# A new instruction order at the head and in the first attention of a two-layer transformer kernel

**Trace summary.** The page is one execution under the profiler, slowest core; times in us unless marked ns, Lnnn a source line. Parts: engine busy times, 40 slices in busy tenths (PEclk is TensorE's granted clock), DMA queues, the critical chain, the costliest instruction groups (busy, mean ns, idle before and its releaser), DMA issues.

```text
span 1038.7 us, 18888 instructions
## 1 busy us (share of the span) xinstructions
PE 706.3 (68%) x4843; PEld 420.3 (40%) x4896; DVE 717.4 (69%) x2378; ACT 577.7 (56%) x1691; POOL 435.4 (42%) x704
## 2 busy tenths in 40 slices
PE   2657666776676855777665757507927698999977
PEld 1324343333343433434333434307913344544555
DVE  6498988787889896898986987222647654545462
ACT  1367787676677775777774866201214465655621
POOL 5226555634544443435353354353165533332120
PEclk9788899898899898898997998657969799999989
DMA  2250100000000010010000010115411222122001
GB/s 64 71 155 25 40 23 24 17 28 23 13 27 22 12 38 12 14 29 21 14 30 21 22 41 21 41 33 135 132 45 32 75 77 79 65 71 70 22 2 40
DMA packets 46936, 44.75 MB, mean 43 GB/s; under 512 B 4748, under 2 KB 34444, under 8 KB 46872
## 3 DMA queue, kind: packets, MB, share of 16 engines
q1 hardware_dynamic: 44568, 37.74, 11.8%
q0 software_dynamic: 2304, 6.29, 2.1%
HBM read 33.01 MB, written 11.01 MB: 42 GB/s over the span
## 4 chain that ended last, share of the span: by engine, by line
DVE 26%; PE 26%; POOL 16%; issue 13%; ACT 10%; DMA 5%; SPq 2%; POOLq 1%; ACTq 0%; DVEq 0%
POOL drop L433 7%; ACT sign L654 6%; DVE rest L1268 4%; DVE top L1249 4%; DVE top L1263 4%; DMA ring<-parts_d 3%; DVE top L1274 3%; DVE top L1256 3%; PE ps L980 3%; PE ps L1015 3%; PE ps L983 2%; PE ps L968 2%; DVE xn_all L1220 2%; PE ps L1145 2%; PE ps L1154 2%
## 5 line engine op out<-in xcount | busy, mean ns | idle before, releaser
L654 ACT ACTIVATE sign<-s_sb,top 128x256 bf16<-128x256 f32 x512 | 253.0, 495 | 70.8 <-DVE top L1249 68.5
L433 POOL TENSOR_SCALAR drop<-s_sb,thr 128x256 bf16<-128x256 f32 x256 | 231.6, 924 | 120.3 <-DVE thr L1323 120.1
L948 PE MATMUL ps<-sign,far_b 128*128 128x512 bf16 x203 | 84.1, 414 | 118.6 <-ACT sign L654 95.4
L949 PE MATMUL ps<-ones_b,low_b 128*128 128x512 bf16 x256 | 106.9, 418 | 44.6 <-ACT sign L654 35.9
L1263 DVE MAX8 top<-ps 128x8 f32<-128x256 f32 x256 | 96.2, 416 | 45.9 <-PE ps L953 45.6
L1331 DVE TENSOR_REDUCE row_max<-ps 128x4 f32<-128x1024 f32 x64 | 78.3, 1224 | 59.2 <-PE ps L968 57.3
L1249 DVE MAX8 top<-s_sb 128x8 f32<-128x256 f32 x256 | 95.2, 412 | 17.3 <-ACT s_sb L664 17.2
L953 PE MATMUL ps<-ring 128*128 (+1 forms) x512 | 106.9, 293 | 0.0
L980 PE MATMUL ps<-pkT,sel 128*128 128x512 bf16 x256 | 106.3, 415 | 0.7 <-ACT e_sb L635 0.3
L983 PE MATMUL ps<-ring 128*128 (+1 forms) x512 | 106.8, 292 | 0.0
L948 PEld LDWEIGHTS ps<-sign,far_b 128*128 128x128 bf16 x256 | 25.2, 99 | 195.0 <-ACT sign L654 124.5
(11 more groups left out here) (154 smaller groups left out, 1285.3 us busy)
## 6 DMA issues: line engine op xcount, KB each, us to landing
ring<-parts_d SPq DMA_DIRECT2D x192, 48.0 KB
ring<-parts_d SPq DMA_DIRECT2D x64, 144.0 KB
parts_d<-hT SPq DMA_DIRECT2D x96, 64.0 KB, 2.6
ring<-in_w SPq DMA_DIRECT2D x16, 256.0 KB, 2.9
ring<-in_w POOLq DMA_DIRECT2D x16, 256.0 KB, 3.9
dispatched<-zero_rows SPq DMA_DIRECT2D x1, 1280.0 KB, 7.5
xg<-dispatched SPq DMA_DIRECT2D x4, 320.0 KB, 4.8
expert_out<-y_sb SPq DMA_DIRECT2D x16, 80.0 KB, 3.0
```

The lines of the kernel that those rows point to most:

```text
L433: ins = nc.gpsimd.tensor_scalar(drop[:, j, qt, :], s_sb[:, p, u, :], thr[:, p, u:u + 1], None, ALU.is_lt)
L654: ins = nc.scalar.activation(sign[:, r, j % 2, qt, :], s_sb[:, p, u, :], ACT.Sign, scale=-1.0, bias=top[:, p, u, 8 * r + 7:8 * r + 8], acc ...
L948: nc.tensor.matmul(out, far_b[:], sign[:, r, j % 2].rearrange("p q n -> p (q n)"), start=True, stop=False, skip_group_check=True)
```

**Old kernel.**

- time, median of 3: 1037.03 us (1034.45 to 1037.17)
- profiled execution, own time: 1040.49 us
- its span: 1038.7 us
- granted PE clock, mean: 0.878
- busy PE / DVE / ACT / POOL over the span: 706.3 / 717.4 / 577.7 / 435.4 us
- DVE busy, 400 to 500 us (first attention): 83.10 us of 100
- PE busy, same stretch: 66.72 us
- ACT busy, same stretch: 67.32 us
- POOL busy, same stretch: 42.37 us
- PE busy, 0 to 10, 10 to 20, 20 to 30, 30 to 40 us: 0.00, 3.65, 3.98, 6.86 us
- granted PE clock there: 1.00, 1.00, 0.88, 0.67

**Reference program.**

```python
x = L0_attn_x                                   # (8, 256, 128)
h = layernorm(x)
Q, K, V = heads(h @ Wq.T + bq), heads(h @ Wk.T + bk), heads(h @ Wv.T + bv)
scores = einsum('bhqd,bhkd->bhqk', Q, K) / sqrt(8)
thresh = top_k(scores, 27)[0][..., -1:]
scores = where(scores < thresh, -inf, scores)
x = x + merge(softmax(scores) @ V) @ Wo.T + bo
...                                             # experts, second attention, MLP
```

**Modification.** In the first attention POOL makes all four mask groups ahead of splitting the peaks. PE makes the turned scores before the first rebuild of a unit rather than after it, and turns the peaks at the last unit of an iteration rather than at the first; ACT saves them there too, and its exps come one unit later. At the head, POOL no longer clears `ring`; ACT clears the rows from 64 on, reading `zero_rows`. The roots (`rstd`) and row statistics are moved ahead of the splitting and of the copies of k and v, the copies of v are separated from those of k, and PE runs 16 products of `ones_b`, each 512 columns wide, whose result nothing reads.

```diff
@@ -343,7 +343,7 @@
                 for g in range(GROUPS):
                     load_stack(L, b * GROUPS + g)
 
-            sp.wait_ge(stack_zeroed[0], 1)
+            sp.wait_ge(stack_zeroed[0], 2)
             load_batch(0, 0)
             load_batch(0, 1)
             for dst, src in ((wqkvo[1][:], w5), (bqk[1][:], bqk1), (bv_b[1][:], bv1.partition_broadcast(P)),
@@ -470,13 +470,11 @@
                 def step(h, p):
                     s, k = back(h, p, 2), back(h, p, 1)
                     if live(s[0]):
-                        masks(*s, 0)
-                        masks(*s, 1)
+                        for j in range(JH):
+                            masks(*s, j)
                     if live(k[0]):
                         split_peaks(0, *k)
                     if live(s[0]):
-                        masks(*s, 2)
-                        masks(*s, 3)
                         stage_v(0, 2 * s[0] + s[1])
 
                 for it in range(FAR):
@@ -525,14 +523,13 @@
                     stage_v(1, it)
 
             rstd(0, 0)
-            nc.gpsimd.memset(ring[:], 0.0).then_inc(stack_zeroed[0], 1)
             rstd(0, 1)
+            rstd(0, 2)
             leave(0, 0, 0)
+            rstd(0, 3)
             leave(0, 0, 1)
-            rstd(0, 2)
             leave(0, 1, 0)
             leave(0, 1, 1)
-            rstd(0, 3)
             nc.gpsimd.memset(v_st[:], 0.0).then_inc(setup_done, 1)
             pool.wait_ge(setup_done, 3)
             pool.wait_ge(consts_in, 16 * 3)
@@ -667,7 +664,7 @@
                 def step(h, p):
                     k, v = back(h, p, 1), back(h, p, LAG + 1)
                     for j in range(JH):
-                        e, first_list, second_list = (unit_back(h, p, j, n) for n in (2 * JH + 1, 1, 2))
+                        e, first_list, second_list = (unit_back(h, p, j, n) for n in (2 * JH + 2, 1, 2))
                         if live(e[0]):
                             exps(0, *e[:2], (e[2],))
                         if live(first_list[0]):
@@ -676,10 +673,10 @@
                             signs(1, *second_list)
                         if live(h):
                             save_scores(h, p, j)
-                        if j == 0 and live(k[0]):
-                            save_pkT(0, *k)
                         if j == 2 and live(v[0]):
                             save_ot(0, 2 * v[0] + v[1])
+                        if j == 3 and live(k[0]):
+                            save_pkT(0, *k)
 
                 for it in range(FAR):
                     step(it // 2, it % 2)
@@ -745,21 +742,26 @@
 
             act.wait_ge(setup_done, 1)
             nc.scalar.activation(warm[:], neg_half[:, 0:1], ACT.Exp)
+            act.wait_ge(setup_dve, 2)
+            for half in range(2):
+                nc.scalar.activation(ring[STACK // 32 * 32:P, half, :].rearrange("p (r n) -> p r n", n=DM),
+                                     zero_rows[STACK // 32 * 32:P].unsqueeze(1).to_broadcast([P - STACK // 32 * 32, RING * HID // DM, DM]),
+                                     ACT.Copy).then_inc(stack_zeroed[0], 1)
             act.wait_ge(weights_in, 16 * 3)
             save_rowsT("qkv0", 0)
             save_q(0)
+            save_rowsT("qkv0", 1)
             part(0, 0, 0)
-            save_rowsT("qkv0", 1)
+            save_q(1)
             part(0, 0, 1)
+            save_rowsT("qkv0", 2)
             part(0, 0, 2)
-            save_q(1)
+            save_q(2)
             part(0, 1, 0)
-            save_rowsT("qkv0", 2)
+            save_rowsT("qkv0", 3)
             part(0, 1, 1)
-            save_q(2)
+            save_q(3)
             part(0, 1, 2)
-            save_rowsT("qkv0", 3)
-            save_q(3)
             attention0()
             save_rowsT("out0", CHUNKS - 1)
             save_rowsT("gates", CHUNKS - 1)
@@ -996,8 +998,8 @@
                 pe.wait_ge(pk_done[L], it + 1)
                 if since(h, p, 1):
                     pe.wait_ge(pkT_saved[L], it)
-                if since(h, p, LAG + 1):
-                    pe.wait_ge(ot_saved[L], it - LAG)
+                if since(h, p, LAG + L):
+                    pe.wait_ge(ot_saved[L], it - LAG + 1 - L)
                 for qt in range(KT):
                     mm = nc.tensor.matmul(ps_pkT[:, qt * P:(qt + 1) * P], pk[:, p, :, :, qt].rearrange("p a j -> p (a j)"), ident_b[:],
                                           start=True, stop=True)
@@ -1032,20 +1034,20 @@
                         if live(h):
                             scores0(h, p, j)
                         first_list, second_list = (unit_back(h, p, j, n) for n in (1, 2))
+                        if live(s[0]):
+                            turned_scores(0, *s, j)
                         if live(first_list[0]):
                             rebuild(0, *first_list)
-                        if live(s[0]):
-                            turned_scores(0, *s, j)
-                        if j == 0 and live(k[0]):
-                            turn_peaks(0, *k)
                         if j == 1 and live(t[0]):
                             turn_back(0, 2 * t[0] + t[1])
                         if live(second_list[0]):
                             rebuild(1, *second_list)
                         if j == 1 and live(v[0]):
                             if live(k[0]):
-                                pe.wait_ge(pkT_saved[0], 2 * k[0] + k[1] + 1)
+                                pe.wait_ge(pkT_saved[0], 2 * k[0] + k[1])
                             sum_values(0, *v)
+                        if j == 3 and live(k[0]):
+                            turn_peaks(0, *k)
 
                 for it in range(FAR):
                     step(it // 2, it % 2)
@@ -1101,6 +1103,10 @@
                 sum_values(1, ITERS // 2 - 1, 1)
                 turn_back(1, ITERS - 1)
 
+            pe.wait_ge(setup_dve, 1)
+            for i in range(16):
+                nc.tensor.matmul(ps[:, 7, :].rearrange("p (a n) -> p a n", n=P), ones_b[:], ones_b[:].unsqueeze(1).to_broadcast([P, JH, P]),
+                                 start=True, stop=True)
             pe.wait_ge(weights_in, 16 * 3)
             turn_rows("qkv0", 0)
             walk(IN0)
@@ -1228,10 +1234,9 @@
                     nc.vector.tensor_tensor(dst, v[:, t * P:(t + 1) * P].rearrange("p (g j d) -> p g j d", g=GROUPS, j=JH),
                                             bv_b[L][:].rearrange("p (g j d) -> p g j d", g=GROUPS, j=JH), ALU.add).then_inc(v_saved[L], 1)
 
-            def save_kv0(c):
+            def save_k0(c):
                 dve.wait_ge(proj_done[0], 3 * c + 2)
                 nc.vector.tensor_scalar(qk_all[:, 1, c * CT:(c + 1) * CT], ps_qkv0(c)[1], bqk[0][:, 1:2], None, ALU.add).then_inc(k_saved[0], 1)
-                save_v(0, c, 3 * c + 3)
 
             def save_kv1(c):
 
@@ -1426,35 +1431,39 @@
 
             nc.vector.memset(ones_b[:], 1.0).then_inc(setup_dve, 1)
             nc.vector.memset(zero_rows[:], 0.0).then_inc(setup_dve, 1)
+            dve.wait_ge(x_in[0], 16)
+            row_stats(0, 0)
             nc.vector.memset(sel[:], 0.0).then_inc(setup_dve, 1)
             nc.vector.memset(pkT[:], 0.0).then_inc(setup_dve, 1)
             nc.vector.memset(low_b[:], -OUT_OF_REACH / P).then_inc(setup_dve, 1)
-            dve.wait_ge(x_in[0], 16)
-            row_stats(0, 0)
-            for i in range(CANDS):
-                nc.vector.memset(need[:, i:i + 1], float(TOPU - i))
             normalize(0, 0)
             dve.wait_ge(x_in[1], 16)
             row_stats(0, 1)
+            for i in range(CANDS):
+                nc.vector.memset(need[:, i:i + 1], float(TOPU - i))
             normalize(0, 1)
+            dve.wait_ge(x_in[2], 16)
+            row_stats(0, 2)
             dve.wait_ge(weights_in, 16 * 3)
             dve.wait_ge(consts_in, 16 * 3)
             dve.wait_ge(setup_done, 2)
-            save_kv0(0)
-            dve.wait_ge(x_in[2], 16)
-            row_stats(0, 2)
+            save_k0(0)
             normalize(0, 2)
+            save_v(0, 0, 3)
             dve.wait_ge(x_in[3], 16)
             row_stats(0, 3)
-            save_kv0(1)
-            normalize(0, 3)
-            save_kv0(2)
             dve.wait_ge(setup_dve, 5)
             nc.vector.tensor_copy(sel[0:PEAKS], sel_f).then_inc(setup_dve, 1)
             nc.vector.tensor_copy(ident_b[:], ident[:]).then_inc(setup_dve, 1)
+            normalize(0, 3)
+            save_k0(1)
+            save_v(0, 1, 6)
             nc.vector.tensor_scalar(far_b[:], ident[:], OUT_OF_REACH, None, ALU.mult).then_inc(setup_dve, 1)
             nc.vector.tensor_scalar(neg_b[:], ident[:], -MASKED, None, ALU.mult).then_inc(setup_dve, 1)
-            save_kv0(3)
+            save_k0(2)
+            save_v(0, 2, 9)
+            save_k0(3)
+            save_v(0, 3, 12)
             attention0()
             dve.wait_ge(route_in, 16 * 4)
             nc.vector.tensor_copy(triu_b[:], triu[:]).then_inc(setup_dve, 1)
```

**Estimate beforehand.** VectorE was taken to set the first attention's pace, and PE's products, stack copies and loads to bound the head. From 1037 us, 35 for VectorE's waits and 13 at the head gave 989 us, range 970 to 1012.

**Effect.** New time over old: 0.963, so faster.

| | before | after |
|---|---|---|
| time, median | 1037.1 us (1034.45 to 1041.46) | 999.53 us (996.15 to 1001.56) |
| ratio, 95% interval | | 0.963 (0.9588 to 0.9673) |
| span of the profiled execution | 1038.7 us | 999.7 us |
| granted PE clock, mean | 0.878 | 0.863 |

The account below looks back on a forecast made before the run.

Parts of the forecast that it names:

- VectorE's standing still was to be won: First attention: VectorE sets the pace; between 60 and 630 us it waited 43.1 us for second rebuilt scores, 12.7 for saved scores.
- moving the peaks and moving the rebuild behind the turned scores would both do it: First attention: peaks turned at the iteration's last unit, long ready; rebuild behind turned scores; removes waits like one of 1.33 us.
- the first mask group is ready about when the signs for the rebuild are: First attention: turned scores wait for the first mask group, about 1.8 us, ending near when the rebuild's signs are there.
- The way to no gain that was feared: First attention: PE stands at masks, VectorE loses 58 us in place of 43.1; 1039 us; chances same 0.04, slower 0.03.
- most of the 55.8 us of VectorE's two waits would go: First attention: most, not all, of VectorE's waits for second rebuilt scores and saved scores would go, 35 us won.
- the term of 35 us: First attention: the forecast gain from VectorE's waits of 55.8 us, 35 of the microseconds subtracted from 1037.
- slower clock stretches: First attention: slower clock stretches stretch PE's queue, so not all of the 55.8 us goes; 35 us won.
- the head would win 13 us with a start near 33: Head: attention's first scores, at 46.42 us before, would start near 33, 13 us earlier.
- The first normalization: Head: 7.49 us beside GpSimd's clearing of the ring, a later one 1.12; with ScalarE clearing about 6.4 us go.
- the forecast's list of bounds: Head: PE's own products, copies to the stack and its loads then bound the first scores; start near 33 us.
- these idle products cost nothing: Head: PE's idle products cost nothing that x does not cost.

**Why the prediction was right in direction and 10 us too hopeful.**

The change was forecast to win 48 us, 35 in the first attention and 13 at the head, and won 37.6; in the traces it is 23.0 us in the first attention and 14.8 at the head. The main cause of the gain is that PE's queue no longer waits for the row peaks in front of the rebuild that VectorE needs: over the last 21 iterations of the first attention this won 28.0 us (399.60 to 371.60), at a granted clock of 0.89 in both. In those iterations PE had stood 20.8 us at the peaks in 17 waits before, and not at all after. With the turning of the peaks put back at the first unit that stretch took 396.82 us.

*That VectorE's standing still was to be won, above all its wait for the second rebuilt scores: right.* That wait fell from 43.1 to 4.2 us over the first attention, and in the last 21 iterations from 29.9 to 1.1 us, which is the size of what they won.

*That moving the peaks and moving the rebuild behind the turned scores would both do it: right, and they are not independent.* With the peaks moved and the rebuild still ahead of the turned scores, the late stretch took 382.55 us, which wins 17 us of the 28. With the turned scores first and the peaks left at the first unit, nothing was won beyond what such stretches differ by. That the exps come one unit later was undone in no run.

*That the first mask group is ready about when the signs for the rebuild are: right in the late iterations,* where PE waited 0.25 to 0.28 us for it in five iterations and 4.06 us in each of the three with an output projection, and otherwise not. In the early iterations it waited 11.8 us in all, in seven. The way to no gain that was feared, PE standing at the masks for 1.8 us in every iteration, 58 us, did not come.

*That most of the 55.8 us of VectorE's two waits would go: wrong, and this is the step that failed.* The wait for saved scores, 12.7 us before, was counted among what goes and grew to 30.9, so that 35.1 of the 55.8 us remained and the term of 35 us measured 23.0. The growth sits in the first eleven iterations, where this wait went from 5.2 to 22.1 us, and which became 5.7 us slower in all (179.21 to 184.90 between the 1st and the 11th threshold; 181.89 to 186.10 in the five traces of this order) while the later ones became faster. There ScalarE makes bf16 pieces of q and k for later batches at the end of each iteration. With the saving of the turned peaks moved to the last unit, it stands just ahead of these pieces and waits for PE's last rebuild; a piece that began 1.38 us ahead of a threshold now begins 1.50 us behind one, and ScalarE's exps and GpSimd's masks, on which the next saved scores hang, come behind it. The masks began 0.56 to 1.18 us behind the threshold in nine of the first ten iterations before, and 2.77 to 5.22 us behind it after. With ScalarE making the pieces behind single units instead, the masks began 0.57 to 0.58 us behind the threshold, the wait for saved scores was 2.9 us, that stretch took 158.19 us and the kernel 969.41 us, 0.9382 (0.9341 to 0.9424) of the time before. With the rebuild put ahead of the turned scores the early wait for saved scores stayed at 20.5 us, so it does not hang on that order; with the peaks back at the first unit it was 4.6. Whether ScalarE's exps would hold the early iterations without GpSimd's masks was not separated. Beside this, VectorE's three waits ahead of the output projections grew from 17.8 to 23.2 us, for which the forecast had no term; no run tells why.

The prediction gave slower clock stretches as the reason why not everything would go. The granted clock was indeed lower in the early iterations, 0.81 against 0.89, 0.80 to 0.86 in the other traces of this order, and 0.95 in the run with the pieces behind single units. So it goes with the place of the pieces; what share of the early loss the slower clock made was not separated.

*That the head would win 13 us with a start near 33: right, 14.8 us and 31.60.* The first normalization went from 7.49 to 1.12 us as forecast. With GpSimd clearing the ring as before, the first scores came 7.2 us later beside the changed kernel, so that one move makes about half of the head's gain. Without the 16 products whose result nothing reads they came 2.7 us later; the earlier roots and row statistics were not undone in any run. What PE waited for last before its first scores is now the load of the stack, 4.47 us, as the forecast's list of bounds had it.

*That these idle products cost nothing: right, and too little said.* Without them the first projections took 1.92 us for two products where they take 1.02, and the first scores came those 2.7 us later; in the kernel's time (1000.69 against 1000.81 us) this could not be seen.

**What to carry to other kernels.**

When an operation is moved to another place in an engine's in-order queue, read not only what it stops holding up, but what now stands right behind it in that queue, and look at the stages of the loop in which extra work is placed there. An average over all iterations hides it: here the last 21 iterations won 28 us, and the first eleven, which carry extra work at their ends, lost 5.7 us where a better place for that work won over 20 against the kernel before. A clearing of memory that is only needed later can go to an engine that is idle then and doesn't stall the one that has the critical work: here ScalarE, where the clearing took 7.12 us and the first scores came 7.2 us earlier.

**What the runs showed of the hardware.**

A VectorE operation can stand for as long as a GpSimd operation on unrelated memory runs: four normalizations of 128x128 took 7.49 us beside a `memset` of 6.94 us on GpSimd, in the kernel before and in both runs of the changed kernel with GpSimd clearing, and 1.12 us beside ScalarE clearing. The longest single one of the four took 6.92 us, the shortest 0.33. The Trainium skill, page "SBUF — State Buffer", section "Who interferes with whom", states that the two engines share a port pair under an exclusive lock and that a `tensor_scalar` can need it, when its operands meet certain conditions; the trace agrees, since the four end 0.65 us after the `memset` does.

In the run with GpSimd clearing, PE did nothing from the end of the 16 unread products at 6.4 us until 13.9 us. Its granted clock was 0.50, and so 1.2 GHz, from 12 to 20 us, and the first chunk's products took 1.91 us for two, where the changed kernel took 1.02:

```profile
18.00:20.00 2.00, 2.00 (x5) 1.05 (x4) 0.74 (x7) 0.00 (x0) 1.01 (x1) 0.50 0.00 0
```

Without the unread products the same pair took 1.92 us while the view still gave a granted clock of 1.00 for 10 to 14 us, and in the kernel before 1.91 us at 1.00 for 18 to 20 us. At the start of this kernel the duration of a known product tells more than that column.
